# Table rows gathered in later stages, blanks in a chain of row sums, and an addition moved from VectorE to GpSimd

## The edit

In the dense stage GpSimd adds the last norm's constant to the nodes' rows (XB), as it did before in the joined stage, VectorE loses that step, and the reload of a row buffer waits for it as well. GpSimd's gathers are spread over its turns. RO is no longer gathered there but in the squares' stage (95 tiles) and in the deviation's stage (105), where the operations on its rows now stand at the end. XD has 130 tiles in the dense stage and the rest in the first messages' stage. XS has 104 tiles ahead of the dense stage, not 112. In the joined stage the eight row sums of a turn are placed in three parts (3, 3, 2) and not four of two, the first of them later, and one blank stands ahead of each wait for the row before. To make room, a scratch buffer of the deviation's stage is halved.

```diff
-        XS_EARLY, XS_DENSE = 112, 88
-        XD_DENSE, XD_FIRST = 56, 128
+        XS_EARLY, RO_SQUARES = 104, 95
+        XD_DENSE = 130
...
@@ tail_pe (tail_act likewise)
                 tr(q["ph"], q["h"]).then_inc(q["h_transposed"], 1)
-            between(0)
             keep(pe, q["blank"], of_n)
...
                 last.then_inc(q["z_ready"], 1)
-            between(1)
+            between(0)
             keep(pe, q["blank"], of_h)
...
                 last.then_inc(q["y_ready"], 1)
-            between(2)
+            between(1)
...
@@ dense, GpSimd
-                        gather_tiles(pool, RO, RT, srcG, 0, NT, last_row, s_g)
-                        gather_tiles(pool, XS, x, srcG, XS_EARLY, NT, last_row, s_g)
-                        gather_tiles(pool, XD, x, dstG, 0, XD_DENSE, last_row, s_g)
-                        pool.wait_ge(s_g, 16 * (NT + NT - XS_EARLY + XD_DENSE))
+                        pool.sem_inc(q["xb_used"], 2)
+                        for w in range(2 * NCH):
+                            c, k = w // 2, w % 2
+                            if k == 0:
+                                pool.wait_ge(s_l[c % 2], (c // 2 + 1) * 32)
+                            pool.wait_ge(q["xb_used"], w + 1)
+                            pool.tensor_tensor(q["XB"][0:NP, k], X[0:NP, c % 2, k * G:(k + 1) * G, :],
+                                               bc(cD[0:NP, 0, :], 1, [NP, G, D]), ALU.add).then_inc(q["xb_ready"], 1)
+                            lo, hi = XS_EARLY + 2 * w, min(XS_EARLY + 2 * w + 2, NT)
+                            gather_tiles(pool, XS, x, srcG, lo, max(lo, hi), last_row, s_g)
+                            lo, hi = 3 * w, min(3 * w + 3, XD_DENSE)
+                            gather_tiles(pool, XD, x, dstG, lo, max(lo, hi), last_row, s_g)
+                        pool.wait_ge(s_g, 16 * (NT - XS_EARLY + XD_DENSE))
...
@@ dense, SyncE
                                 sp.wait_ge(s_x, c - 1)
+                                sp.wait_ge(q["xb_ready"], c * 2 - 2)
                                 node_dma(sp, X[0:NP, u], nodes(x_v, c), s_l[u])
...
@@ dense, VectorE: tail_dve no longer adds the constant
-                                     R[0:NP, 1 - u, k * G:(k + 1) * G, :], 0, p=NP)
+                                     R[0:NP, 1 - u, k * G:(k + 1) * G, :], p=NP)
...
@@ first_messages, GpSimd
-                        gather_tiles(pool, XD, x, dstG, XD_DENSE, XD_FIRST, last_row, s_g)
+                        gather_tiles(pool, XD, x, dstG, XD_DENSE, NT, last_row, s_g)
...
@@ means_and_squares, GpSimd
-                        gather_tiles(pool, XD, x, dstG, XD_FIRST, NT, last_row, s_g)
-                        pool.wait_ge(s_g, 16 * (NT - XD_FIRST))
+                        gather_tiles(pool, RO, RT, srcG, 0, RO_SQUARES, last_row, s_g)
+                        pool.wait_ge(s_g, 16 * RO_SQUARES)
...
@@ update (the deviation's stage)
-                hit = sb_in(st, name + "_hit", [P, G, 2 * P], bf16)
+                hit = sb_in(st, name + "_hit", [P, G // 2, 2 * P], bf16)
...
+                        gather_tiles(pool, RO, RT, srcG, RO_SQUARES, NT, last_row, s_g)
...
-                            last.then_inc(s_w, 1)
-                            eng.wait_ge(s_w, c + 1)
+                                if j % (G // 2) == G // 2 - 1:
+                                    last.then_inc(s_w, 1)
+                                    eng.wait_ge(s_w, c * 2 + j // (G // 2) + 1)
...
+                        dve.wait_ge(s_g, 16 * (NT - RO_SQUARES))
...
@@ tails_and_sums
+                CHAIN = (range(0, 3), range(3, 6), range(6, G))
...
-                            for j in range(2 * part, 2 * part + 2):
+                            for j in CHAIN[part]:
                                 eng.matmul(pS[:, j % 2, 0:D], S2[:, u, j, :], m[:, u, j, :], start=True, stop=False)
+                                keep(eng, q["blank"], 1)
                                 of = R[:, u, j - 1, :] if j else R[:, 1 - u, G - 1, :]
                                 wait_past(eng, s_go, v * G + j)
                                 eng.matmul(pS[:, j % 2, 0:D], S1[:, u, j, :], of, start=False, stop=True)\
                                     .then_inc(s_d, 1)
```

More of the change, by code:

```diff
@@ L216, in gnn_program @@
         RO = sb_in(early, "RO", [P, NT, 2])
-        RI = sb_in(early, "RI", [P, NT])
-        gF = sb_in(early, "gF", [P, NT])
         tab_st = ExitStack()
@@ L871, in turn @@
                             w = (i * 2 + u) * 2 + k
-                            step.turn(w, TAIL_STEPS, flags[2] and (flags[0] or k == 0))
+                            step.turn(w, TAIL_STEPS - 1, flags[2] and (flags[0] or k == 0))
                             if flags[0] and k == 0:
@@ L1104, in _ @@
                         last_row = pool.to_reg(N - 1)
-                        gather_tiles(pool, XD, x, dstG, XD_DENSE, XD_FIRST, last_row, s_g)
-                        pool.wait_ge(s_g, 16 * (XD_FIRST - XD_DENSE))
+                        gather_tiles(pool, XD, x, dstG, XD_DENSE, NT, last_row, s_g)
+                        pool.wait_ge(s_g, 16 * (NT - XD_DENSE))
                     @block.sync
@@ L1111, in _ @@
                         ends_sp_done(sp, q)
[L1113 to L1127, removed]
         with phase(), nc.Block() as block:
@@ L1131, in _ @@
             def _(dve):
-                step = Steps(dve, "ri_dve")
-                after_gather(dve, step)
-                step(dve.memset(M[:, :, D:W1], 1.0))
+                s_one = sem("ones_column")
+                dve.memset(M[:, :, D:W1], 1.0).then_inc(s_one, 1)
+                dve.wait_ge(s_one, 1)
         first_messages()
@@ L1205, in gnn_program @@
         means_and_squares()
-        early.close()
         carries("l0d", D, into=True)
@@ L1219, in update @@
                 Wt = sb_in(st, name + "_Wt", [P, 2 * P])
-                hit = sb_in(st, name + "_hit", [P, G, 2 * P], bf16)
+                hit = sb_in(st, name + "_hit", [P, G // 2, 2 * P], bf16)
+                s_g = sem(name + "_gathered")
                 jI = sb_in(st, name + "_jI", [P, P], i32); jF = sb_in(st, name + "_jF", [P, P])
@@ L1230, in _ @@
                         pool.iota(pI_[:, :], [[1, 1]], channel_multiplier=1).then_inc(s_io, 1)
+                        last_row = pool.to_reg(N - 1)
+                        gather_tiles(pool, RO, RT, srcG, RO_SQUARES, NT, last_row, s_g)
                     @block.sync
@@ L1265, in body @@
                                 last = eng.scalar_tensor_tensor(
-                                    hit[:, j, :], S2[:, u, j:j + 2, :].rearrange("p g j -> p (g j)"),
+                                    hit[:, j % (G // 2), :], S2[:, u, j:j + 2, :].rearrange("p g j -> p (g j)"),
                                     srcF[:, bass.ds(c * G + j, 1)], Wt[:, :], ALU.is_equal, ALU.mult,
                                     accum_out=lastR[:, bass.ds(c * G + j, 1)])
-                            last.then_inc(s_w, 1)
-                            eng.wait_ge(s_w, c + 1)
+                                if j % (G // 2) == G // 2 - 1:
+                                    last.then_inc(s_w, 1)
+                                    eng.wait_ge(s_w, c * 2 + j // (G // 2) + 1)
                             eng.sem_inc(s_sf, 1)
@@ L1274, in _ @@
                         step.base, step.k = per * NCH + 2, 0
+                        dve.wait_ge(s_g, 16 * (NT - RO_SQUARES))
+                        of_t = t[:, :, :, :].rearrange("p u g d -> p (u g d)")
+                        lone, row, other = (of_t[:, n * NT:(n + 1) * NT] for n in range(3))
+                        step(dve.tensor_scalar(lone, RO[:, :, 0], 0.0, None, ALU.is_equal))
+                        step(dve.tensor_scalar(row, lone, float(FAR), -1.0, ALU.mult, ALU.add))
+                        step(dve.tensor_tensor(row, row, RO[:, :, 0], ALU.add))
+                        dve.tensor_copy(riI[:, :], row)
+                        step(dve.tensor_copy(other, srcG[:, :]))
+                        step(dve.tensor_tensor(other, other, row, ALU.subtract))
+                        step(dve.tensor_scalar(other, other, -float(N), None, ALU.add))
+                        step(dve.tensor_tensor(other, other, lone, ALU.mult))
+                        step(dve.tensor_scalar(row, row, float(N), None, ALU.add))
+                        step(dve.tensor_tensor(row, row, other, ALU.add))
+                        step(dve.tensor_copy(gI[:, :], row))
+                        step(dve.tensor_scalar(OD[:, :], RO[:, :, 1], 1.0, None, ALU.max))
                         dve.tensor_scalar(goes[:, :], lastR[:, :], 0.0, None, ALU.is_equal)
@@ L1326, in gnn_program @@
         update("l0e", T1, deviation, 1, deviation_root)
+        early.close()
         def attributes():
@@ L2176, in turn @@
                             if four:
-                                rows(eng, w - 3, 1 - u, 3)
+                                rows(eng, w - 3, 1 - u, 2)
                             if three:
```

(4 more changed lines are left out.)

## What the kernel has to compute

```python
edge_index = jnp.stack([src, dst])
h = jnp.maximum(_layernorm(x, axis=-1), 0.0)
x = x + _L0_gnn_ref(h, edge_index)      # deviation of the messages at each target
h = jnp.maximum(_layernorm(x, axis=-1), 0.0)
x = x + _L1_gnn_ref(h, edge_index, edge_attr_64, ...)   # attention with 5 heads, then norm, FC, norm
h = jnp.maximum(_layernorm(x, axis=-1), 0.0)
x = x + _L2_gnn_ref(h, src, dst, edge_weight, 50000)    # weighted sums of rows of edges
h = jnp.maximum(_layernorm(x, axis=-1), 0.0)
x = x + _L3_gnn_ref(h, src, dst, L3_gnn_W, L3_gnn_b)    # normalised sums, W, relu
```

## Where the time went without the edit

| | |
|---|---|
| time, median of 3 runs | 3642.58 us |
| profiled execution, its own time | 3636.97 us |
| span of the profiled execution | 3635.3 us |
| busy: VectorE, TensorE, GpSimd, ScalarE | 67%, 60%, 58%, 24% |
| granted TensorE clock, mean of the execution | 0.769 |

### Its profile

One profiled execution on the slowest core, in us unless ns is written; L12 is line 12 of the kernel. 1 busy time (PEld: TensorE's weight loads), 2 busy tenths in 40 slices (PEclk: granted clock), 3 DMA queues, 4 the chain that ended last, 5 costly groups with the idle time before them and its releaser, 6 DMA issues. The chain is left out here.

```text
span 3635.3 us, 50535 instructions
## 1 busy us (share of the span) xinstructions
PE 2171.2 (60%) x12900; PEld 1612.3 (44%) x12900; DVE 2440.7 (67%) x5031; ACT 872.8 (24%) x2257; POOL 2119.5 (58%) x1847
## 2 busy tenths in 40 slices
PE   2667777824754438888870488676766631114874
PEld 1224555513544325666650377555655521113552
DVE  7997888847757718999963699666666644553221
ACT  0003444412110015555530144322222200000000
POOL 4865777766720007777740356437676656773776
PEclk9999999965975579999985799865565655556986
DMA  2001222310335441111111100023333344333210
GB/s 98 17 14 45 59 62 74 74 33 22 124 101 183 149 87 32 31 31 31 31 50 1 36 0 1 13 69 58 52 52 56 52 114 140 113 108 84 66 65 30
DMA packets 155874, 223.40 MB, mean 61 GB/s; under 512 B 87605, under 2 KB 102521, under 8 KB 154146
## 3 DMA queue, kind: packets, MB, share of 16 engines
q1 hardware_dynamic: 80462, 174.94, 15.4%
q0 software_dynamic: 68544, 33.77, 7.3%
q10 hardware_dynamic: 6804, 13.97, 1.0%
HBM read 164.63 MB, written 63.98 MB: 63 GB/s over the span
## 5 line engine op out<-in xcount | busy, mean ns | idle before, releaser
L2155 POOL DMA_INDIRECT TT<-XS,idY x200 | 363.4, 1817 | 189.2 <-ACT XS L2170 113.5
L1619 POOL DMA_INDIRECT XS<-T,riI x200 | 230.2, 1151 | 324.2 <-issue 318.5
L1951 POOL TENSOR_TENSOR l1e_Gd<-XS,LG 128x320 f32 (+1 forms) x200 | 171.3, 877 | 273.4 <-POOLq L1943 165.9
L480 POOL DMA_INDIRECT XS<-in_x_dram,srcG x200 | 268.7, 1344 | 66.1 <-issue 66.1
L2287 POOL DMA_INDIRECT XS<-TT,gI x200 | 225.2, 1126 | 105.3 <-issue 61.8
L480 POOL DMA_INDIRECT RO<-RT,srcG x200 | 219.9, 1100 | 104.7 <-issue 63.5
L480 POOL DMA_INDIRECT XD<-in_x_dram,dstG x200 | 223.2, 1116 | 90.7 <-issue 63.2
L2447 POOL DMA_INDIRECT out_dram<-l3c_R,dstS x200 | 212.7, 1063 | 87.2 <-issue 62.1
L914 PE MATMUL l3a_en_ps<-M,l3a_en_sfl 128*2 (+1 forms) x400 | 46.6, 309 | 315.6 <-DVEq L2309 315.6
L1635 POOL TENSOR_TENSOR l1c_Y<-l1c_Y,attB 128x320 f32<-128x320 f32 x200 | 162.9, 815 | 94.2 <-ACT l1c_Y L1678 92.8
L612 PE MATMUL dn_blank<-ones 128*128 128x512 bf16 x798 | 202.2, 386 | 9.0 <-PEq L86 9.0
(11 more groups left out here) (450 smaller groups left out, 6247.8 us busy)
## 6 DMA issues: line engine op xcount, KB each, us to landing
l0e_S<-srcP SPq DMA_DIRECT2D x25, 576.0 KB
l0c_s_S<-dstP SPq DMA_DIRECT2D x25, 512.0 KB
l0e_s_S<-dstP SPq DMA_DIRECT2D x25, 512.0 KB
l1c_S<-dstP SPq DMA_DIRECT2D x50, 256.0 KB
l1g_S<-dstP SPq DMA_DIRECT2D x25, 512.0 KB, 4.7
XS<-srcP SPq DMA_DIRECT2D x25, 512.0 KB, 3.9
l3c_s_S<-dstP SPq DMA_DIRECT2D x25, 512.0 KB
M<-in_x_dram SPq DMA_DIRECT2D x25, 448.0 KB
```

Of the source, the lines that this page charges most:

```text
L480: pool.indirect_dma_start(out=to[:, t_, :], out_offset=None, in_=table, in_offset=bass.IndirectOffsetOnAxis(ap=index[:, t_:t_ + 1], axis=0 ...
L1619: pool.indirect_dma_start(out=XS[:, t_, :], out_offset=None, in_=T1, in_offset=bass.IndirectOffsetOnAxis(ap=riI[:, t_:t_ + 1], axis=0), bo ...
L1951: last = eng.tensor_tensor(Gd[:, hf % 2, j, :, :], XS[:, bass.ds(t_, 1), :].broadcast_to([P, H, D]), LG[:, 1, bass.ds(t_, 1), :].rearrange ...
L2155: pool.indirect_dma_start(out=TT, out_offset=bass.IndirectOffsetOnAxis(ap=idY[:, t_:t_ + 1], axis=0), in_=R[:, v % 2, j, :], in_offset=Non ...
```

## Forecast, written ahead of the run

The prediction took GpSimd's gathers to set the dense stage's end. From 3642.6 us it took 48 us gained there, 4 us lost to moved rows and 8 us gained in the joined stage: 3590 us, likely 3545 to 3628.

## On the chip

The edit saved 1.4% of the run time.

The changed kernel takes 3591.3 us (median of 4 runs, 3583.89 to 3592.34), the kernel before 3641.28 us beside it; the ratio is 0.9859, with a 95% interval from 0.9842 to 0.9876. The profiled execution has a span of 3589.4 us, 45.9 us less than before.

| stage, from and to | before | after | difference |
|---|---|---|---|
| dense: first row reduction to that of the first messages' stage | 494.3 | 441.5 | -52.8 |
| first messages: to the squares' first addition | 125.0 | 125.6 | +0.6 |
| squares: first addition to the next stage's first matmul | 137.5 | 146.5 | +9.0 |
| deviation: first comparison to the next stage's first matmul | 206.0 | 214.1 | +8.1 |
| joined: first row reduction to the last row's first matmul | 582.7 | 563.1 | -19.6 |

The account below looks back on a forecast made before the run.

Parts of the forecast that it names:

- the one that was named: Dense stage: GpSimd, not VectorE, sets the end; its 344 gathers run to 784 us, VectorE has then waited 42 us.
- that term: Dense stage: fewer gathers on GpSimd and VectorE's lost additions end the stage near 737 us, 48 us gained.
- GpSimd needs 9 us a turn: Dense stage: five gathers and one addition of 1.86 us are about 9 us, so VectorE follows GpSimd for most turns.
- The moved gathers: Squares' and deviation's stages: moved gathers fit, index operations cancel, the smaller hit buffer adds waits; 4 us lost.
- just fill: Squares' stage: the 95 gathers moved there take about 135 us and just fill it.
- 8 us to the blanks: Joined stage: eight more blanks a turn lengthen the chain in places but lift the clock; 8 us gained, least certain term.
- the turn that it read: Joined stage: a 23 us turn in which VectorE waits 7.2 us for the root behind the row chain.
- the sum: Whole kernel: 3642.6 - 48 + 4 - 8 = 3590 us, from the dense, moved-gather and joined terms.
- The strongest other way: Joined stage: clock stays down, 200 blanks cost 86 us, kernel 3685 us; no own chance, slower overall 0.08.

## Review

### Why the prediction was right in the time, and where its steps were not

**The time.** 3590 us was forecast and 3591.3 us measured, from 3641.28 us. The main cause is the one that was named: in the dense stage GpSimd's 344 gathers ran until 785 us while VectorE had ended at 746 us, and with 118 of them moved to later stages the dense stage takes 52.8 us less. With the addition put back on VectorE and the same 118 gathers moved away, the stage is still 38.7 us shorter than before; the addition on GpSimd brings the other 14 us, up to 20 us by the other profiles with this dense stage.

**The size of that term was right, the way to it was not.** The step said that GpSimd needs 9 us a turn, with 1.86 us for an addition, and that VectorE follows it for most turns. The addition took 1.27 us, GpSimd needed about 8.2 us for five gathers and one addition, and it waited for VectorE, 44 us in all: some 1.2 us in about every fourth turn in the middle of the stage, and 2.6 to 6.7 us ahead of each of the last six additions. VectorE stayed the slower one, with 8.5 us a turn on average. It lost 50 operations of 0.69 us, 34.6 us together, but its turns end only 12 us earlier (746 to 733.5 us; some 5 us more in a second profile). Every other turn did get shorter by the whole operation, from 8.35 to 7.62 us; the turns between stayed near 9 to 9.9 us. There the small operation on 8 columns began under GpSimd's addition and took 0.63 to 0.73 us in place of 0.17 us, 21.0 us for the 50 against 9.0 us, and 20.5 us (9.4 before) went into waits for ScalarE, which itself waited for TensorE. With the addition back on VectorE the small operation took 8.7 us again, so it is the addition that lengthens it. In one turn GpSimd's addition ran from 698.67 to 699.94 us, and the small operation, begun at 699.34 us, ended at 699.97 us; in the other turns, too, it ended just behind the addition. The Trainium skill (SBUF — State Buffer, section "Who interferes with whom") says that a VectorE instruction in a mode with two ports and a GpSimd instruction exclude each other for an instruction's whole length. The trace agrees with the length of the wait; that the small operation ran in such a mode no run here shows.

**The moved gathers: the term was too small, and the step that failed is that 95 gathers "just fill" the squares' stage.** 4 us were counted as lost there and in the deviation's stage, net of the twelve operations that move from one place to the other. Measured are 9.0 and 8.1 us, 13 us net of the same 4. By the count of gathers the step was right: the last was issued at 999 us and the stage's other engines ended at 999.2 us. What it left out came behind: the landing, until 1001.4 us, and GpSimd's drain, the last operation of its block in the profile, 7.8 us, for which all engines waited until 1009.5 us. With 80 gathers in place of 95 the drain ended at 985 us, ahead of ScalarE, and the stage took 136.7 us, as before the change (137.5 us), while the deviation's stage, with 120 gathers, took no longer than with 105. The deviation's 8.1 us are 4.5 us between the first and the last of its comparisons, where each chunk now has a second wait because the scratch buffer is halved (3.6 us of idle time ahead of the fifth comparison of a chunk, where there was none), and 3.6 us of the operations that moved there.

**The joined stage: a gain was forecast, from the wrong half of the change.** The step gave 8 us to the blanks and nothing to the placing of the rows, which it did not weigh at all. Nor was the turn that it read, 23 us with a wait of 7.2 us, a typical one: the steady turns alternated between 21.8 us (5.3 us of wait) and 25.9 us (9.6 us). The stage gained 19.6 us. Without any blanks, with the rows placed as changed, it took 557.8 us, 5 us less than with both (no more than two profiles of a stage can differ by, but the kernel itself was 8 to 10 us faster); with the old placing and no blanks it was back at 584.2 us (582.7 us in the kernel before). So the placing alone is enough for the whole gain. The blanks are not without effect: with the old placing and six of them a turn the stage took 553.5 us, at a granted clock of 0.73 where the same order without them had 0.63; as the order was the same, it is the clock that shortens the turn there. Both do the same thing, and it is done only once: they let TensorE reach its higher clock earlier in a turn, after the pause of 7 to 9 us in which it waits for VectorE. With neither, nearly every second turn stays at the lower level through both of its groups of eight matmuls and takes 25.9 us. With the clock up, more blanks seem to do no more than lengthen the chain: in the last part of a turn the first row's copy starts 0.81 us after the part's first matmul with them, and 0.65 us without. The new placing has a price of its own, too: VectorE's product of 8 columns behind the root now begins under GpSimd's addition of 1.86 us and ends just behind it. It takes 21.8 us for the 25 in the changed kernel, 6.7 us before, and 4.6 us with the old placing and six blanks. These are some 15 us more of VectorE's time in the stage, and they may be why the old placing with blanks is the fastest of the four; no run moved that addition. The Trainium skill (TensorE: Matmul & The Clock Gate, section "HAM oscillation — how this bites in real kernels") advises, for thin matmuls that wait in every step, to do all matmuls of a tile ahead of the wait, so that TensorE's clock stays up. This case agrees for the rise: with the eight larger matmuls straight behind the transposes, and the waits of the row chain after them, the granted clock of the stage was 0.75; with the old placing, and no blanks either, it was 0.63.

**How the sum held.** The dense stage came out 1 us from its term of 48 us (49 us, once the twelve operations that moved away are taken out; other profiles have up to 6 us more), the moved gathers 9 us worse, the joined stage 12 us better, and the other stages, whose own work the change leaves as it was, 9 us slower in the profile. The profile's span is 46 us shorter, the timed median 50 us, where the sum had 52. The forecast is this near by luck: its errors were of opposite sign. The strongest other way that it named, a clock that stays down under 200 blanks and a kernel of 3685 us, did not occur: no turn of the changed kernel took 25.9 us.

### What to carry to other kernels

Where a queue of small gathers sets a stage's end, move them to stages whose GpSimd is idle, but leave room there for the drain at a block's end as well: here 7.8 us that no count of gathers shows. Before work is moved off VectorE to GpSimd, look at what VectorE runs at that moment: 34.6 us taken off won 14 to 20. Against a clock that falls in each pause, try TensorE's long, unbroken work ahead of the chain that waits, and blanks in the chain, each by itself first: here each won 26 to 31 us of the stage, and both together no more than one. And where a new order moves one engine's work, look at what now runs beside it on the others.

### What the runs showed of the hardware that was not expected

GpSimd's drain at the end of a block with gathers can take long, and not in proportion to them: in the squares' stage 5.9 us behind 72 gathers, 6.6 behind 80 and 7.8 behind 95, in the deviation's stage 25.4 us behind 105 but 10.8 behind 120, and 0.46 us behind the 344 of the dense stage before, where 226 gathers with additions now have 10.5 us. It repeats: 7.8 us in all six profiles with 95 gathers in the squares' stage, 25.4 us in all six with 105 in the deviation's. It costs nothing where the engine is done early. What sets its length was not found.

A VectorE operation on 8 columns, 0.17 us by itself, waits out an addition of 512 columns that runs on GpSimd when it begins: wherever it took clearly longer, it ended 0.03 to 0.04 us behind that addition. It took up to 0.73 us in the dense stage and up to 1.62 us in the joined one. Beside a gather or a scatter of GpSimd alone it kept to 0.17 us, with few exceptions (0.20 to 0.23 us).

The same addition on GpSimd, 512 columns wide, took 1.27 us in the dense stage, on 125 partitions, and 1.86 us in the joined one, on 128. The partitions are not the reason: the first three additions of the joined stage, ahead of the first row that GpSimd adds into DRAM, took 1.27 us as well. What slows the later ones was not tried.
